# Another order of the stages on all five engines, from the first expert product on

## What was changed

Both sets of lists are replaced. Up to the first expert product (H-0) the lists of the first set stay as they are, but for two of GpSimd's later entries and the queue of transfers; from there on the same stages stand in another order on every engine. No stage's code, no wait, no buffer and no size is changed. The lists, before (-) and after (+):

```diff
 FIRST_ORDER = {
     "tensor": """Hot-12 A3-0 K1-0 A3-1 A4-0 A4-1 Hot-1 A6-0 A6-1 A7-0 A7-1 A8-0 A8-1 Hot-3 Warm-0 P0-0 Warm-1 K1-1 Warm-2
-        A14-0 A14-1 Hot-1 A15 Hot-2 H-0 A3' H-1 Y-0 H-2 A4' Y-1 A6' A18 A7' A19 A8' H-3 Y-2 H-4 Y-3 A14' H-5 A15'
-        Y-4 H-6 Y-5 H-7 Y-6 H-8 Y-7 H-0' Y-8 A18' H-1' Y-0' H-2' A19' Y-1' C3 H-3' C4 H-4' Y-2' H-5' Y-3' C6 Y-4'
-        C8 H-6' Y-5' H-7' Y-6' H-8' Y-7' C12 Y-8'""",
+        A14-0 A14-1 Hot-1 A15 Hot-2 H-0 A3' H-1 H-2 A4' A6' Y-0 A18 A7' A8' A19 H-3 Y-1 H-4 Y-2 A14' H-5 A15' Y-3
+        Y-4 H-6 Y-5 H-7 Y-6 H-8 Y-7 H-0' Y-8 A18' H-1' Y-0' H-2' A19' Y-1' H-3' Y-2' C3 H-4' C4 C6 Y-3' H-5' Y-4'
+        C8 H-6' Y-5' H-7' Y-6' H-8' C12 Y-7' Y-8'""",
-    "scalar": """K0 A3-0 A3-1 E6-0 E6-1 A7-0 A7-1 A10-0 A10-1 W-1 V-0 V-1 A14-0 A14-1 A15 A16 H-0 A3' H-1 H-2 E6' A6' A18
-        P2-0 M0 A7' P5-0 P6-0 A10' H-3 H-4 A14' H-5 A15' A16' H-6 H-7 P5-1 H-8 H-0' P5-2 A18' H-1' P5-3 H-2' C3
-        H-3' H-4' M0' C6 P6-1 C7 H-5' C8 H-6' P4-0 H-7' H-8' P6-2 C12 P6-3""",
+    "scalar": """K0 A3-0 A3-1 E6-0 E6-1 A7-0 A7-1 A10-0 A10-1 W-1 V-0 V-1 A14-0 A14-1 A15 A16 H-0 H-1 A3' H-2 E6' A6' A7'
+        M0 P2-0 A18 P5-0 A10' H-3 H-4 P6-0 A14' H-5 A15' A16' H-6 P5-1 H-7 H-8 P5-2 H-0' P4-0 H-1' A18' H-2' M0'
+        P5-3 H-3' C3 H-4' C6 C7 H-5' C8 H-6' P6-1 H-7' H-8' C12 P6-2 P6-3""",
     "vector": """K0 A0-0 A1-0 A0-1 A1-1 A2-0 A2-1 K1-0 A4 A5-0 A5-1 A6-0 A6-1 A7-0 A7-1 A0' A9-0 A9-1 B9-0 B9-1 A11-0
-        B11-0 A12-0 A11-1 B11-1 A12-1 K1-1 A13-0 A13-1 A1' A15-0 A15-1 A16 A2' A17 W-2 L-0 B2 R-0 P1-4 W-3 L-1
-        P1-0 P1-1 R-1 A4' A5' M1 W-4 L-2 W-5 A7' M2 T-0 A9' B9' A11' B11' C4 A12' T-1 P1-2 L-3 A13' W-6 T-2 L-4
-        W-7 L-5 A16' A15' A17' T-3 W-8 T-4 L-6 R-0' P1-3 L-7 T-5 T-6 L-8 R-1' T-7 M1' L-0' T-8 C0 C1 L-1' C2 M2'
-        L-2' L-3' T-0' C5 L-4' T-1' T-2' T-3' C7 L-5' C9 T-4' L-6' T-5' C4' C10 L-7' T-6' C11 P2-0 L-8' T-7' C12
+        B11-0 A12-0 A11-1 B11-1 A12-1 K1-1 A13-0 A13-1 A1' A15-0 A15-1 A16 A2' P1-0 A17 W-2 L-0 R-0 A4' P1-4 L-1
+        R-1 M1 B2 A5' W-3 P1-1 W-4 L-2 A7' A9' M2 B9' A11' B11' A12' W-5 P2-0 L-3 T-0 A13' L-4 T-1 A15' W-6 T-2
+        L-5 A16' A17' W-7 W-8 T-3 T-4 L-6 R-0' T-5 C4 L-7 T-6 L-8 R-1' M1' L-0' T-7 T-8 C0 L-1' M2' T-0' L-2'
+        P1-2 C1 T-1' C2 L-3' C5 T-2' L-4' C7 T-3' P1-3 L-5' C9 C4' C10 T-4' L-6' T-5' L-7' C11 T-6' L-8' T-7' C12
         T-8'""",
...
 LAST_ORDER = {
-    "tensor": """Fa-0 Fa-1 Fa-2 Fb-0 C3' Fb-1 C4' Fc-0 Ft-0 C6' Fa-3 Ft-1 Fc-1 Fb-2 C8' Ft-2
-        Fb-3 Fc-2 Ft-3 C12' Fc-3 Fa-0' DT Fa-1' X-0 X-1 Fb-0' X-2 Fa-2' Fb-1' Fc-0'
-        X-3 Ft-0' X-4 Fa-3' Ft-1' DA Fc-1' Fb-2' Sm-0 Sx-0 Sx-1 Sm-1 Sx-2 Sx-3 Fc-2' Z-0 Z-1 Z-2 Ft-2' Sm-2 Sb-0
-        Fb-3' Z-3 Fc-3' Sc-0 Sm-3 Sb-1 DT' Sd-0 Sc-1 X-0' X-1' Sb-2 Se-0 X-2' Sd-1 Sc-2 Sg-0 X-3' X-4' Sb-3 DA'
-        Sd-2 Se-1 Sm-0' Sc-3 Sx-0' Sg-1 Sx-1' Sd-3 Se-2 Sm-1' Se-3 Sg-2 Sx-2' Sx-3' Sg-3 Sm-2' Sb-0' Z-0' Z-1'
-        Sb-1' Sc-0' Z-2' Sc-1' Sd-0' Sb-2' Se-0' Sm-3' Sc-2' Sg-0' Sd-1' Z-3' Sb-3' Se-1' Ft-3' Sc-3' Sd-2' Sg-1'
-        Se-2' Sd-3' Sg-2' Se-3' Sg-3'""",
+    "tensor": """Fa-0 Fa-1 C3' Fa-2 Fb-0 C4' Fb-1 Fc-0 C6' Ft-0 Fa-3 Ft-1 Fb-2 C8' Ft-2 Fc-1 Fb-3 Fc-2 Ft-3 C12' Fc-3
+        Fa-0' DT Fa-1' X-0 X-1 Fb-0' Fa-2' X-2 Fb-1' Fc-0' X-3 X-4 Ft-0' Fa-3' Ft-1' DA Fc-1' Fb-2' Sm-0 Sx-0
+        Sx-1 Ft-2' Sx-2 Sm-1 Sx-3 Z-0 Fc-2' Sm-2 Fb-3' Z-1 Z-2 Fc-3' Sm-3 Sb-0 Z-3 Sb-1 Sc-0 X-0' X-1' DT' Sd-0
+        Sc-1 X-2' Sb-2 Se-0 Sd-1 Sc-2 Sg-0 X-3' X-4' Sb-3 DA' Sd-2 Se-1 Sm-0' Ft-3' Sc-3 Sx-0' Sx-1' Sg-1 Sd-3
+        Se-2 Sm-1' Se-3 Sg-2 Sx-2' Sx-3' Sg-3 Z-0' Sm-2' Sb-0' Z-1' Sc-0' Sm-3' Sb-1' Z-2' Sc-1' Sd-0' Sb-2'
+        Se-0' Sd-1' Sc-2' Sg-0' Z-3' Sb-3' Se-1' Sd-2' Sc-3' Sg-1' Se-2' Sd-3' Sg-2' Se-3' Sg-3'""",
...
     "vector": """...
-        Fa-3' Fb-2' Sm-0 Fc-1' Sm-1 Fe-3' Fc-2' Sa-0 Sa-1 Sy-0 Fb-3' Sm-2 Fc-3' Sm-3 Sc-0 Sy-1 Sa-2 DT' D1' Sc-1
-        X-0' Sy-2 X-1' D2' X-2' Sa-3 Sg-0 D3' Sc-2 X-3' Sy-3 X-4' Sm-0' Sc-3 Sg-1 Sa-0' Sm-1' Sg-2 Sg-3 Sm-2'
-        Sa-1' Sy-0' Sy-1' Sc-0' Sa-2' Sc-1' Sy-2' Sm-3' Sa-3' Sc-2' Sg-0' Sy-3' Sc-3' Sg-1' Sg-2' Sg-3'""",
+        Fa-3' Fb-2' Fc-1' Sm-0 Sm-1 Fe-3' Fc-2' Sm-2 Sa-0 Fb-3' Sa-1 Fc-3' Sy-0 Sm-3 Sy-1 Sc-0 Sa-2 X-0' DT' D1'
+        Sc-1 D2' Sy-2 X-1' X-2' Sc-2 Sg-0 Sa-3 X-3' D3' X-4' Sy-3 Sc-3 Sg-1 Sm-0' Sa-0' Sg-2 Sg-3 Sm-1' Sa-1'
+        Sy-0' Sm-2' Sc-0' Sy-1' Sa-2' Sc-1' Sm-3' Sy-2' Sa-3' Sg-0' Sc-2' Sy-3' Sc-3' Sg-1' Sg-2' Sg-3'""",
```

More of the change, by code:

```diff
@@ L94 @@
-    "gpsimd": """P1-0 P1-1 K0 P1-2 A1-0 A1-1 P1-3 P1-4 W-0 P0-0 A12-0 A12-1 A1' W-1 V-0 V-1 P1-5 W-2 W-3 W-4 W-5 A12' P6-0
-        W-6 W-7 W-8 P5-0 P5-1 P0-1 P0-2 C1 P6-1 P5-2 P4-0 C10 P5-3 P6-2 Z0 P6-3""",
+        A14-0 A14-1 Hot-1 A15 Hot-2 H-0 A3' H-1 H-2 A4' A6' Y-0 A18 A7' A8' A19 H-3 Y-1 H-4 Y-2 A14' H-5 A15' Y-3
[4 more added lines that the diff above has]
+        P5-3 H-3' C3 H-4' C6 C7 H-5' C8 H-6' P6-1 H-7' H-8' C12 P6-2 P6-3""",
@@ L96 @@
+    "gpsimd": """P1-0 P1-1 K0 P1-2 A1-0 A1-1 P1-3 P1-4 W-0 P0-0 A12-0 A12-1 A1' W-1 V-0 P1-5 W-2 V-1 W-3 W-4 A12' P5-0 W-5
+        W-6 W-7 W-8 P0-1 P4-0 P5-1 P6-0 C1 C10 P5-2 Z0 P5-3 P6-1 P0-2 P6-2 P6-3""",
     "vector": """K0 A0-0 A1-0 A0-1 A1-1 A2-0 A2-1 K1-0 A4 A5-0 A5-1 A6-0 A6-1 A7-0 A7-1 A0' A9-0 A9-1 B9-0 B9-1 A11-0
-        B11-0 A12-0 A11-1 B11-1 A12-1 K1-1 A13-0 A13-1 A1' A15-0 A15-1 A16 A2' A17 W-2 L-0 B2 R-0 P1-4 W-3 L-1
-        P1-0 P1-1 R-1 A4' A5' M1 W-4 L-2 W-5 A7' M2 T-0 A9' B9' A11' B11' C4 A12' T-1 P1-2 L-3 A13' W-6 T-2 L-4
@@ L101 @@
+        P1-2 C1 T-1' C2 L-3' C5 T-2' L-4' C7 T-3' P1-3 L-5' C9 C4' C10 T-4' L-6' T-5' L-7' C11 T-6' L-8' T-7' C12
         T-8'""",
-    "sync": """K0 W-0 K5 K2 K1 W-1 K3 W-2 P5-0 P6-0 P0-0 W-3 W-4 W-5 P1-0 W-7 W-6 W-8 P5-1 P5-2 P5-3 P6-1 P6-3 P6-2""",
+    "sync": """K0 W-0 K5 K2 K1 W-1 K3 P6-1 W-2 P0-0 W-3 P5-0 W-4 P6-0 P1-0 W-5 W-6 P5-2 P5-1 W-7 W-8 P5-3 P6-2 P6-3""",
 }
@@ L1146 @@
-    "sync": """Ft-0 Ft-1 Ft-2 Cs Ft-3 DA Db-0 Ft-0' Db-1 Db-3 Db-2 Cs' DA' Db-0' Sg-0 Ft-1' Db-1' Db-2' Db-3' Sg-1 Sg-2
-        Ft-2' Ft-3' Sg-3 Sg-0' Sg-1' Sg-2' Sg-3'""",
+    "tensor": """Fa-0 Fa-1 C3' Fa-2 Fb-0 C4' Fb-1 Fc-0 C6' Ft-0 Fa-3 Ft-1 Fb-2 C8' Ft-2 Fc-1 Fb-3 Fc-2 Ft-3 C12' Fc-3
[4 more added lines that the diff above has]
+        Se-0' Sd-1' Sc-2' Sg-0' Z-3' Sb-3' Se-1' Sd-2' Sc-3' Sg-1' Se-2' Sd-3' Sg-2' Se-3' Sg-3'""",
@@ new lines @@
+    "scalar": """Fe-0 Fa-0 Fe-1 Fa-1 C3' Fe-2 Fa-2 Fc-0 C6' Ft-0 C7' Ft-1 Fe-3 C8' Fa-3 Ft-2 Fc-1 Fc-2 Ft-3 C12' Fc-3
+        Fa-0' DT Fe-0' Fe-1' X-0 X-1 Fa-1' Xs-0 Fa-2' X-2 Fe-2' De Fc-0' Xs-1 X-3 Xs-2 X-4 Ft-0' Xs-3 Fa-3' Ft-1'
+        Xs-4 DA Fc-1' Sx-0 Sx-1 Ft-2' Sx-2 Fe-3' Fc-2' Sx-3 Z-0 Z-1 Z-2 Fc-3' Z-3 Sc-0 X-0' Sq-0 Sq-1 X-1' DT'
+        Sc-1 Xs-0' Sd-0 De' Se-0 X-2' Sc-2 Sd-1 Sq-2 Xs-1' X-3' Xs-2' X-4' DA' Xs-3' Xs-4' Sd-2 Sq-3 Se-1 Sc-3
+        Sx-0' Sx-1' Sd-3 Se-2 Se-3 Sx-2' Sx-3' Z-0' Z-1' Sc-0' Sc-1' Sq-0' Z-2' Sq-1' Sd-0' Se-0' Sc-2' Sq-2'
+        Sd-1' Se-1' Ft-3' Z-3' Sq-3' Sc-3' Sd-2' Se-2' Sd-3' Se-3'""",
@@ new lines @@
+    "gpsimd": """C1' Wz-0 Wz-1 Xb Fe-0 Fe-1 Fe-2 Fe-3 Wz-2 C10' Wz-3 Wz-0' Fe-0' Fe-1' Fe-2' Pd-0 Pd-1 Xb' Fe-3' Sb-0 Sb-1
+        Pd-2 Sq-0 Sq-1 Sb-2 Sb-3 Pd-3 Sq-2 Sq-3 Pd-0' Pd-1' Pd-2' Sb-0' Sb-1' Pd-3' Sq-0' Sb-2' Sb-3' Wz-1' Wz-2'
+        Sq-1' Sq-2' Sq-3' Wz-3'""",
+    "vector": """C0' C1' Fa-0 C2' Fa-1 Fe-0 Fe-1 Fa-2 Fb-0 C5' Fb-1 Fc-0 Fe-2 Fa-3 C7' Fe-3 Fb-2 C9' C10' Fc-1 Fb-3 C11'
+        Fc-2 C12' Fc-3 Fa-0' DT Fa-1' D1 Fe-0' Fe-1' X-0 D2 Fb-0' X-1 Fa-2' X-2 D3 Fc-0' Fb-1' Fe-2' X-3 X-4
+        Fa-3' Fb-2' Fc-1' Sm-0 Sm-1 Fe-3' Fc-2' Sm-2 Sa-0 Fb-3' Sa-1 Fc-3' Sy-0 Sm-3 Sy-1 Sc-0 Sa-2 X-0' DT' D1'
+        Sc-1 D2' Sy-2 X-1' X-2' Sc-2 Sg-0 Sa-3 X-3' D3' X-4' Sy-3 Sc-3 Sg-1 Sm-0' Sa-0' Sg-2 Sg-3 Sm-1' Sa-1'
+        Sy-0' Sm-2' Sc-0' Sy-1' Sa-2' Sc-1' Sm-3' Sy-2' Sa-3' Sg-0' Sc-2' Sy-3' Sc-3' Sg-1' Sg-2' Sg-3'""",
@@ L1148 @@
+    "sync": """Ft-0 Ft-1 Cs Ft-2 Ft-3 Ft-0' DA Db-0 Db-1 Db-2 Db-3 Cs' DA' Sg-0 Db-0' Db-1' Db-2' Db-3' Ft-1' Ft-2'
+        Ft-3' Sg-1 Sg-2 Sg-3 Sg-0' Sg-1' Sg-2' Sg-3'""",
 }
```

## What the kernel has to compute

```python
x = x + gat0(layernorm(x), adj)          # attention over the nodes of a graph, then elu
x = x + moe(layernorm(x))                # the experts
x = x + gat1(layernorm(x), adj)          # a second attention, then gelu
x = x + slices(layernorm(x))             # slicing, a two-way scan, back to the nodes

def moe(x):                              # 1 shared and 8 routed experts, the best 2 weighted
    shared = gelu(x @ W1s + b1s) @ W2s + b2s
    mask = top2_weights(softmax(x @ Wr))
    h = gelu(einsum('bsd,edf->bsef', x, W1p) + b1p)
    return shared + einsum('bsed,bse->bsd', einsum('bsef,efd->bsed', h, W2p) + b2p, mask)

def slices(x):
    fx, xm = x @ W_fx.T + b_fx, x @ W_x.T + b_x            # 8 heads of 64
    sw = softmax((xm @ W_slice.T + b_slice) / temp)        # 64 slices
    st = einsum(fx, sw) / (sw.sum(nodes) + 1e-5)
    z, xBC, dt = split(st @ in_w.T)
    xBC = silu(conv3(xBC) + conv_b)
    y = scan_forwards(xBC, dt) + scan_backwards(xBC, dt) + skip
    y = rmsnorm(y * silu(z)) @ hy_out_w.T
    return einsum(y, sw) @ out_w.T + out_b
```

## Where the time went without the edit

| | |
|---|---|
| time, median of 3 runs | 297.79 us (297.59 to 298.66) |
| profiled execution: own time | 299.62 us |
| profiled execution: span of its slowest core (core 3) | 297.9 us |
| spans of the 8 cores | 294.7 to 297.9 us |
| granted TensorE clock, mean, core 3 / core 5 (the shortest) | 0.988 / 0.999 |
| TensorE busy with matmuls | 269.7 us, 91% |
| VectorE busy | 237.4 us, 80% |
| ScalarE busy | 200.8 us, 67% |
| GpSimd busy | 111.8 us, 38% |

### One profiled run, no edit

The page is one execution under the profiler, slowest core; times in us unless marked ns, Lnnn a source line. Parts: engine busy times, 40 slices in busy tenths (PEclk is TensorE's granted clock), DMA queues, the critical chain, the costliest instruction groups (busy, mean ns, idle before and its releaser), DMA issues. The chain is left out here.

```text
span 297.9 us, 7366 instructions; the slowest of 8 cores (294.7 to 297.9 us)
## 1 busy us (share of the span) xinstructions
PE 269.7 (91%) x2809; PEld 178.8 (60%) x2809; DVE 237.4 (80%) x599; ACT 200.8 (67%) x363; POOL 111.8 (38%) x127
## 2 busy tenths in 40 slices
PE   8987877989999999995886899999789999998995
PEld 3543665668677487773365455666545567756564
DVE  6799989979898677985878799869979978688720
ACT  2559899999999999994366566881334953233341
POOL 7339253416701003333452020841751645272400
PEclk9999999999999999999699999999999999999999
DMA  5884728002310002000002102083600017240020
GB/s 114 198 256 128 196 73 222 1 2 57 97 46 2 2 2 73 0 2 0 2 11 63 37 4 51 7 130 48 144 2 18 3 32 168 64 124 2 3 56 24
DMA packets 18587, 18.36 MB, mean 62 GB/s; under 512 B 11868, under 2 KB 14199, under 8 KB 18552
## 3 DMA queue, kind: packets, MB, share of 16 engines
q1 hardware_dynamic: 18552, 17.90, 25.1%
HBM read 14.94 MB, written 0.59 MB: 52 GB/s over the span
## 5 line engine op out<-in xcount | busy, mean ns | idle before, releaser
L824 DVE TENSOR_TENSOR g_lo<-banks,g_hi 128x512 bf16<-128x512 f32 x72 | 46.7, 684 | 10.3 <-ACT banks L718 10.0
L717 ACT ACTIVATE g_hi<-banks,b 128x512 bf16<-128x512 f32 x72 | 53.3, 741 | 1.3 <-PE banks L591 1.0
L718 ACT ACTIVATE banks<-banks,b 128x512 f32<-128x512 f32 x72 | 51.7, 718 | 0.0
L604 PE MATMUL banks<-w_hi,g_hi 128*128 128x128 bf16 x288 | 49.2, 219 | 1.5 <-DVE X L840 0.9
L606 PE MATMUL banks<-w_hi,g_lo 128*128 128x128 bf16 x288 | 49.2, 219 | 0.0
L605 PE MATMUL banks<-w_lo,g_hi 128*128 128x128 bf16 x288 | 49.2, 219 | 0.0
L589 PE MATMUL banks<-h2hi,w_hi 128*128 128x512 bf16 x72 | 27.3, 380 | 5.4 <-DVE g_lo L824 5.4
L604 PEld LDWEIGHTS banks<-w_hi,g_hi 128*128 128x128 bf16 x288 | 28.2, 98 | 3.9 <-issue 1.7
L605 PEld LDWEIGHTS banks<-w_lo,g_hi 128*128 128x128 bf16 x288 | 28.2, 98 | 1.3
L606 PEld LDWEIGHTS banks<-w_hi,g_lo 128*128 128x128 bf16 x288 | 28.2, 98 | 0.0
L591 PE MATMUL banks<-h2hi,w_lo 128*128 128x512 bf16 x72 | 27.3, 379 | 0.0
(11 more groups left out here) (299 smaller groups left out, 704.3 us busy)
## 6 DMA issues: line engine op xcount, KB each, us to landing
dA_rows<-dA_dram SPq DMA_DIRECT2D x16, 256.0 KB, 4.7
w_stage<-in_experts SPq DMA_DIRECT2D x7, 512.0 KB, 5.6
inw_stage<-in_in_wT SPq DMA_DIRECT2D x4, 584.0 KB, 6.0
swT<-swp SPq DMA_DIRECT2D x32, 64.0 KB, 2.3
w_stage<-in_experts SPq DMA_DIRECT2D x4, 256.0 KB, 5.6
wo_stage<-in_hy_outT SPq DMA_DIRECT2D x4, 256.0 KB, 4.6
out_x<-X SPq DMA_DIRECT2D x8, 64.0 KB, 1.7
X<-in_x SPq DMA_DIRECT2D x2, 128.0 KB, 2.4
```

The source lines that it names most:

```text
L604: pe.matmul(out, m.g_hi[e % 3][:, k, tok(t)], m.w_hi[:, e, d], start=(k == 0), stop=False)
L717: act.activation(m.g_hi[e % 3][:, k, :], psH[k][:], ACT.Gelu, bias=bias)
L718: act.activation(psH[k][:], psH[k][:], ACT.Gelu, bias=bias).then_inc(c.gelu, 1)
L824: dve.tensor_tensor(m.g_lo[e % 3][:, k, :], psH[k][:], m.g_hi[e % 3][:, k, :], ALU.subtract).then_inc(p.lo, 1)
```

## Expected

It took ScalarE as the limit until about 137 us, then TensorE and VectorE together behind the barrier. The sum was +1.0 - 1.7 - 1.1 = -1.8 us, thus 296.0 us, with a range of 291.5 to 300.0 us.

## On the chip

Change in run time: +2.1%.

The changed kernel takes 304.75 us (median of 4 runs, 303.58 to 305.38), against 298.06 us for the kernel before in the same series: a ratio of 1.021, with a 95% interval of 1.018 to 1.024. It is 6.7 us slower. The profiled execution of the kernel after took 305.23 us itself, and its slowest core spans 303.5 us (before: 299.62 us and 297.9 us).

What follows compares the result with a forecast made beforehand.

Steps and rivals of the forecast that it cites:

- What bounds the kernel: Whole kernel: ScalarE with its gelus until about 137 us, then TensorE and VectorE share the limit behind the barrier.
- 1.0 us lost in the expert stage: Expert stage: TensorE makes Y-0 ahead of A18 and A7', which could leave ScalarE without work; estimated loss 1.0 us.
- 1.7 us back from the waits for U and K: Second attention, TensorE: new places of Fc-3' and Sb-0 answer waits of 1.1 and 0.8 us; 1.7 of 1.9 us regained.
- 1.1 us from the hole at 160 us: TensorE, stretch from 160 us: C3', C4' and C6' of the second attention come earlier; 1.1 of 2.0 us regained.
- The hole of 3.0 us from 210 us on: TensorE behind the barrier: 3.0 us without work in the stretch from 210 us, counted among the holes.
- The prediction's way to a slower end: Second half: VectorE is the true limit, ScalarE's hole grows to 3 us, a further half-clock stretch; about 301 us.
- a scan order: Second half, VectorE: its scans now come later, behind Sm-2 and Fb-3'; part of the slower case of about 301 us.
- a hole at Y-0: Expert stage: gap in ScalarE's work while TensorE makes Y-0; estimated 1.0 us, 3 us in the slower case.

## Review

### Why the prediction was wrong: where GpSimd's work lands was left out

**The measured outcome and its main cause.** The reordered kernel is 6.7 us slower (304.75 us against 298.06 us, 1.021). The cause is that GpSimd's new order puts its work on top of VectorE's normalisations, and these stood until GpSimd was through. The four normalisations at the end of group 0's second attention (C11) took 5.11 us beside 5.3 us of unbroken GpSimd work, against 1.10 us beside an idle GpSimd in the kernel before. With nothing but GpSimd's list of the first set (the stages up to the barrier) changed, so that it rests there, the reordered kernel took 298.72 us; with its list of the second set (behind the barrier) cleared of VectorE's normalisations too, 295.42 us, 0.7% faster than the kernel before (297.96 us beside these runs). So the places of GpSimd's work alone are worth 9.3 us. In the other direction, GpSimd's work moved onto the same instructions in the otherwise untouched kernel before cost 0.8% (299.63 us against 297.96 us).

**How 4.0 us become 5.2 us.** In the stretch from the last gelu to the barrier the collision costs 10.8 - 5.6 = 5.2 us. VectorE accounts for 5.11 - 1.10 = 4.0 us. TensorE waits 4.2 us for the normalised tiles, and after that its granted clock is at 0.50 and then 0.74 for 4 us, in which it does 22 and 30 matmuls of the last two expert products where 40 and 40 would go: 28 matmuls, at 40 in 2 us some 1.4 us. In the second set clearing GpSimd's list took 3.6 us off 154.6 us (151.0 us are left); of the two groups of normalisations there, one had grown from 1.11 to 3.24 us and the other from 1.11 to 1.94 us. Some 0.8 us of the 3.6 us are a stretch of half clock behind the barrier, which went as well: six of eight cores had it at 154.6 us and more, the two without it needed 153.7 and 153.9 us.

The Trainium skill states this as a rule of ports: in the page "SBUF — State Buffer", section "SBUF: two separate sides", VectorE and GpSimd share one pair of ports under an exclusive lock, whose loser fully blocks, and it names VectorE's instructions in a 2-port mode among those that need it. By that rule the traces agree: the normalisation was not slowed in proportion, it stood until GpSimd paused, and the instructions that read PSUM kept 0.69 us and 1.12 us. The page has the ports held for one instruction; here a normalisation of 0.33 us stood through three GpSimd instructions in a row, 2.96 us, and it is this measurement that gives the size of the loss. That the normalisation runs in a 2-port mode is taken from the page's rule and shown by no row.

**The steps of the prediction.**

- *What bounds the kernel: ScalarE in the expert stage, TensorE and VectorE behind the barrier.* This held. ScalarE was as busy as before, and from about 180 us on TensorE was nearly full.
- *1.0 us lost in the expert stage, as Y-0 now stands ahead of A18 and A7', work that ScalarE needs.* The size was near (109.8 to 111.2 us, 1.4 us lost), but that was luck, as the place was wrong. The lists were misread: in the old one both Y-0 and Y-1 stand ahead of A18 and A7', in the new one only Y-0 does. ScalarE waited 0.8 us for TensorE in A7', and still the first gelu of expert 3 came 1.0 us earlier than before, counted from the first of expert 0 (23.8 against 24.8 us). The loss came at expert 6: from the first gelu of expert 5 to that of expert 6 it took 9.2 us against 7.7 us. There TensorE's new list has two second products in a row ahead of H-6, for whose first bank ScalarE waited 1.1 us (core 3), and ScalarE's exponential of the router waited another 0.5 us for VectorE. No run took this apart.
- *1.7 us back from the waits for U and K, and 1.1 us from the hole at 160 us, 2.8 us in all.* The order did bring nearly this much: both waits are gone, and with GpSimd out of the way the second set took 151.0 us against 154.4 us. Some 0.9 us of these 3.4 us are a stretch of half clock behind the barrier, which six cores of the kernel before have and no core with both of GpSimd's lists cleared has: the two cores of the kernel before without it needed 153.5 and 153.6 us, and so did all eight in the run that left the second set as before and moved only GpSimd's work in the first. (One of the six, core 4, needed no more than these, 153.6 us, so the 0.9 us are an estimate.) That leaves some 2.5 us for the order against 2.8 us predicted. The earlier hole shrank from 2.0 to 1.2 us in the changed kernel. The hole of 3.0 us from 210 us on was no measure of the gain, as 1.9 us of it were a pause that only core 3 shows.
- *The step that failed:* it read the lists of TensorE, ScalarE and VectorE for waits on each other, and took the time of every instruction as given. The moves in GpSimd's lists got no term in the sum and no word. But they set how long VectorE's normalisations take: C11 took 5.11 us in place of 1.10 us, and GpSimd's lists alone made 9.3 us, where the sum had nothing. The prediction's way to a slower end, VectorE as the true limit behind the barrier with a stretch of half clock and 301 us, named the right engine and the right follower, but a scan order and a hole at Y-0 as the cause, and it stopped 3.8 us short.
- *Nothing was expected at the end of the first set.* Without the collision, the new lists take 1.9 us off the stretch from the last gelu to the barrier (7.5 to 5.6 us). TensorE's C12 (the transposes of what C11 normalised) ahead of the expert product Y-7' is the move that stands out there, but it was not run by itself without the collision. Putting C12 back behind Y-7' in the slow kernel gave 306.06 us, no gain, as VectorE was still late.

**What stays open.** The medians of the eight cores of the profiled execution account for 3.9 us (the four stretches sum to 294.4 us before and 298.3 us after), and its slowest core for 5.6 us. The step from 3.9 to 5.6 us lies mostly in how far the slowest core stands behind the others, which is 303.5 us against a median of 300.9 us here. This core (core 4) made its first gelu 2.3 us later than the median one; its VectorE waited 2.2 us for the first load of x where core 3 waited 0.5 us, and core 4 of the old order with only GpSimd's work moved was as late (first gelu at 24.5 us), so this is not the new order's doing. The step from 5.6 to 6.7 us is that of the profiled executions themselves: that of the kernel before took 1.6 us more than its median (299.62 against 298.06 us), that of the kernel after 0.5 us more. As both GpSimd edits together move the time from 1.021 to 0.993 of the kernel before, this does not touch the main cause.

### What to carry to other kernels

When the order of GpSimd's work changes, look at which of VectorE's SBUF-to-SBUF instructions it now overlaps, even if no semaphore joins the two and GpSimd is 36% busy: compare the mean time of the same line in both traces, as a longer instruction is no wait and stands in no list of waits. Put GpSimd's fills and splits where VectorE reads PSUM or idles, above all not right behind the small GpSimd instruction that VectorE's next group waits for. And before an order is judged bad, clear it of such collisions: here it was worth 0.7% and looked like a loss of 2.1%.

### What the runs showed of the hardware

- One normalisation of 128x128 took 0.33 to 0.35 us with GpSimd idle, up to 2.96 us beside it in the changed kernel, and up to 3.31 us in the kernel before with GpSimd's work moved onto it. Within C11 of the changed kernel the four took between them (minimum, median and maximum in ns, core 3):

```profile
L191 DVE TENSOR_SCALAR xh_c<-X,mv_c,rstd_c x4: 328/1916/2961, 129.5 to 134.3; 128x128 f32<-128x128 f32 x4
```

- In the changed kernel VectorE got one instruction in when GpSimd went from its first to its second instruction (at 131.3 us), and then stood through three in a row, of 1.16, 0.96 and 0.96 us. In the kernel before with GpSimd's work moved, it got none in at either change (131.0 and 131.9 us). What lets it in at one change and not at another stays open. GpSimd itself was not slowed: 2.40 us for the split in both kernels. Plain fills (a memset, which reads nothing) held VectorE's normalisation as surely as the splits did.
- The blocked instruction counts as busy: with the same 599 instructions VectorE is busy 241.7 us in the changed kernel and 235.7 us with only GpSimd's two lists cleared (core 3; kernel before 237.4 us).
- After a TensorE wait of 4.2 us the granted clock went to 0.50 (1.2 GHz) soon after work came back; with TensorE's C12 behind Y-7', waits of 1.9 and 2.8 us were followed by 0.50 over the whole of Y-8', the last expert product of the first set, on core 3, and over its first part on core 0. With a wait of 0.2 us in the same place the two products ran without such a stretch.
